# Query and key factors computed per chunk inside the attention stage, with the diagonal key block last

## The diff under test

The second stage is gone. The projection stage also makes the softplus of the clocks and the maximum of the positions per chunk, and stores positions, gates and clocks to DRAM. The attention stage does the two units of chunk 0 before its first scores, and those of chunk c+1 while chunk c is attended: the exponential of the positions on ScalarE, sums, divisors, reciprocal and scaling on VectorE, factors and the split on GpSimd. VectorE does one piece after the masks of each head group, whose diagonal key block now comes last. The products leave PSUM undivided; the sums of a chunk go to DRAM, are inverted as one tile in the next chunk, spread back by 16 loads, and multiplied in. The rings of key tiles and of exponentials are one buffer shorter. v is written by ScalarE straight into the layout that the products read. New waits, loads and stores of SyncE stand in its program between the loads of one head group and those of the next.

```diff
...
+                dve.wait_ge(s_wr, USES * c + 2)
+                clocks = gx[:, KT * CH:].rearrange("p (t h) -> p t h", h=H)
+                v.tensor_tensor(clocks, clocks, clockb[:, :].rearrange("p (a h) -> p a h", a=1).to_broadcast([P, TPC, H]),
+                                ALU.add).then_inc(s_clk, 1)
...
+                dve.wait_ge(s_rt, BACK * c)
+                step(v.tensor_scalar(gd[:, :], ga[:, :], 1.0, -1.0, ALU.add, ALU.add))
+                step(v.tensor_tensor(gd[:, :], ga[:, :], gd[:, :], ALU.subtract))
+                step(v.tensor_tensor(gd[:, :], gd[:, :], gl[:, :], ALU.add))
+                v.scalar_tensor_tensor(out=gd[:, :], in0=gx[:, :], scalar=0.0, in1=gd[:, :],
+                                       op0=ALU.max, op1=ALU.add).then_inc(s_softclk, 1)
+                dve.wait_ge(s_softclk, c + 1)
...
+                dve.wait_ge(s_wr, USES * c + 2 + KT)
+                v.tensor_reduce(keep["pmax"][:, :, bass.ds(c, 1)].rearrange("p m a -> p (m a)"), px[:, :, :], AX.X,
+                                ALU.max).then_inc(s_pmax, 1)
...
             def body(c, before, after):
+                act.wait_ge(s_softclk, c)
+                for use in range(2):
+                    act.wait_ge(s_w, USES * c + use + 1)
+                    lo = KT * CH + use * 2 * H
+                    s.activation(gx[:, lo:lo + 2 * H], ps_w[:, use, 0:2 * H], ACT.Copy).then_inc(s_wr, 1)
+                act.wait_ge(s_pmax, c)
+                act.wait_ge(s_ptout, 16 * c)
                 for m in range(KT):
-                    act.wait_ge(s_w, USES * c + m + 1)
-                    s.activation(keep["pt"][:, m, bass.ds(c * CH, CH)], ps_w[:, m % 2, :], ACT.Identity,
+                    use = 2 + m
+                    act.wait_ge(s_w, USES * c + use + 1)
+                    s.activation(px[:, m, :], ps_w[:, use % 2, :], ACT.Identity,
...
-def stack_phase(nc, a, keep):
...
-    SLOTS = [(n, k) for n, (c, g) in enumerate(GROUPS) for k in (c, *range(c))]
+    SLOTS = [(n, k) for n, (c, g) in enumerate(GROUPS) for k in (*range(c), c)]
     STEPS = [(n, s, j) for s, (n, k) in enumerate(SLOTS) for j in range(TPC)]
-    SRING, KRING, ERING, LAG = 3, 5, 4, 2
+    SRING, KRING, ERING, LAG = 3, 4, 3, 2
...
+            def load_unit(c, m):
+                if c:
+                    sp.wait_ge(s_pe, KT * (c - 1) + m + 1)
+                sp.dma_start(pt[m][:, :], pt_dram[m, c]).then_inc(s_pt[m], 16)
+                if c:
+                    sp.wait_ge(s_rec, KT * (c - 1) + m + 1)
+                    sp.wait_ge(s_full, KT * (c - 1) + m + 1)
+                sp.dma_start(clk[m][:, :], clk_dram[m, c]).then_inc(s_in[m], 16)
+                sp.dma_start(gt[m][:, :], gt_dram[m, c]).then_inc(s_in[m], 16)
+                sp.dma_start(qk[m][:, :, :], qkt[m, c]).then_inc(s_in[m], 16)
+            def store_unit(c, m):
+                sp.wait_ge(s_high, KT * c + m + 1)
+                for w in range(2):
+                    for r in HIGH[w]:
+                        sp.dma_start(rows_out[w, r, m, c], high[:, w, :].bitcast(F32)).then_inc(s_rows[m], 16)
+                sp.wait_ge(s_low, KT * c + m + 1)
+                for w in range(2):
+                    for r in LOW[w]:
+                        sp.dma_start(rows_out[w, r, m, c], low[:, w, :].bitcast(F32)).then_inc(s_rows[m], 16)
...
+            def load_denominators(c):
+                for i in range(2):
+                    sp.wait_ge(s_att[i], 32 * GH * NG // 2 * (c + 1))
+                sp.dma_start(den[:, :], a["den"][c].rearrange("h (b n) -> (h b) n", b=BLOCKS)).then_inc(s_den, 16)
+            def spread_denominators(c):
+                sp.wait_ge(s_rden, c + 1)
+                sp.dma_start(a["rden"][c].rearrange("h (b n) -> (h b) n", b=BLOCKS), den[:, :]).then_inc(s_rdenout, 16)
+                sp.wait_ge(s_rdenout, 16 * (c + 1))
+                if c:
+                    sp.wait_ge(s_norm, c)
+                for h in range(H):
+                    lo = h % (H // KT) * DH
+                    sp.dma_start(rdenb[lo:lo + DH, h // (H // KT), :],
+                                 a["rden"][c, h:h + 1, :].to_broadcast([DH, CH])).then_inc(s_rdenb, 16)
+            for m in range(KT):
+                load_unit(0, m)
+            sp.dma_start(causal[:, :], a["causal"]).then_inc(s_const, 16)
+            for m in range(KT):
+                store_unit(0, m)
+            load_unit(1, 0)
+            for n, (c, g) in enumerate(GROUPS):
+                if g % 2 == 0:
+                    sp.wait_ge(s_rows[g // 2], 16 * STORES * (c + 1))
+                if n >= 2:
+                    sp.wait_ge(s_st, PAIRS * (ends[n - 2] + 1))
+                load(qs[n % 2], 0, g, c, s_q[n % 2])
+                for s, (of, k) in enumerate(SLOTS):
+                    if of == n:
+                        if s >= KRING:
+                            sp.wait_ge(s_st, PAIRS * TPC * (s - KRING + 1))
+                        load(ks[s % KRING], 1, g, k, s_k[s % KRING])
+                if n >= 2:
+                    store_sums(n - 2)
+                if g == 0:
+                    if c:
+                        store_unit(c, 1)
+                    if c + 1 < NCH:
+                        load_unit(c + 1, 1)
+                if g == 1 and c:
+                    load_denominators(c - 1)
+                if g == 2:
+                    if c:
+                        spread_denominators(c - 1)
+                    if c + 1 < NCH:
+                        store_unit(c + 1, 0)
+                    if c + 2 < NCH:
+                        load_unit(c + 2, 0)
...
+            def numerator(c, m):
+                u = KT * c + m
+                pool.wait_ge(s_div, u + 1)
+                g_.tensor_tensor(gt[m][:, :], gt[m][:, :], ge8[m][:, :], ALU.mult).then_inc(s_num, 1)
+            def factors(c, m):
+                u = KT * c + m
+                pool.wait_ge(s_rec, u + 1)
+                pool.wait_ge(s_num, u + 1)
+                pool.wait_ge(s_full, u)
+                g_.tensor_tensor(fac[:, 0, :], gt[m][:, :], rec[m][:, :], ALU.mult).then_inc(s_rge, 1)
+                pool.wait_ge(s_rge, 2 * u + 1)
+                g_.tensor_tensor(rec[m][:, :], rec[m][:, :], pcs8[m][:, :], ALU.mult).then_inc(s_rge, 1)
+                pool.wait_ge(s_rge, 2 * u + 2)
+                g_.tensor_tensor(fac[:, 1, :], rec[m][:, :], pexp[m][:, :], ALU.mult).then_inc(s_fac, 1)
+            def parts(c, m):
+                u = KT * c + m
+                pool.wait_ge(s_full, u + 1)
+                if u:
+                    before = u - 1
+                    pool.wait_ge(s_rows[before % KT], 16 * STORES * (before // KT + 1))
+                g_.tensor_copy(high[:, :, :], full[:, :, :]).then_inc(s_high, 1)
+                pool.wait_ge(s_high, u + 1)
+                g_.tensor_tensor(low[:, :, :], full[:, :, :], high[:, :, :].bitcast(F32), ALU.subtract).then_inc(s_low, 1)
+            for m in range(KT):
+                numerator(0, m)
+                factors(0, m)
+                parts(0, m)
+            for c, g in GROUPS:
+                if c + 1 < NCH:
+                    if g == 0:
+                        numerator(c + 1, 0)
+                        factors(c + 1, 0)
+                    if g == 1:
+                        parts(c + 1, 0)
+                        numerator(c + 1, 1)
+                    if g == 2:
+                        factors(c + 1, 1)
+                    if g == 3:
+                        parts(c + 1, 1)
...
+            def positions(c, m):
+                u = KT * c + m
+                act.wait_ge(s_pt[m], 16 * (c + 1))
+                act.wait_ge(s_fac, u - 1 if u > 1 else 0)
+                s.activation(pexp[m][:, :], pt[m][:, :], ACT.Exp, bias=npmax[:, m:m + 1]).then_inc(s_pe, 1)
...
+                if on_diagonal(step) and j == TPC - 1 and g < KT and c + 1 < NCH:
+                    positions(c + 1, g)
...
+            def sums(c, m):
+                u = KT * c + m
+                dve.wait_ge(s_pe, u + 1)
+                dve.wait_ge(s_in[m], 48 * (c + 1))
+                v.tensor_tensor(pexp[m][:, :], pexp[m][:, :], clk[m][:, :], ALU.mult).then_inc(s_pexp, 1)
+                dve.wait_ge(s_pexp, u + 1)
+                dve.wait_ge(s_carry, u)
+                dve.wait_ge(s_div, u)
+                v.tensor_tensor_scan(pcs[:, :], ones1[:, :].to_broadcast([P, CH]), pexp[m][:, :], pcarry[:, m:m + 1],
+                                     ALU.mult, ALU.add).then_inc(s_scan, 1)
+            def divisors(c, m):
+                u = KT * c + m
+                dve.wait_ge(s_scan, u + 1)
+                dve.wait_ge(s_fac, u - 1 if u > 1 else 0)
+                v.tensor_copy(pcarry[:, m:m + 1], pcs[:, CH - 1:CH]).then_inc(s_carry, 1)
+                v.tensor_scalar(pcs8[m][:, :], pcs[:, :], 1e-8, 1.0 / QSCALE, ALU.add, ALU.mult)
+                v.tensor_scalar(ge8[m][:, :], gt[m][:, :], 1e-8, None, ALU.add).then_inc(s_div, 1)
```

(214 more changed lines are left out.)

321 lines of the change are left out of this document (57 added, 264 removed).

## What the kernel has to compute

```python
x1, h1 = layernorm(x), ln1(layernorm(x))            # T = 4096 tokens, D = 256, 16 heads of 16
q, k = rope(l2norm(h1 @ Wq)), rope(l2norm(h1 @ Wk)); v = h1 @ Wv
clock = softplus(h1 @ clock_w + clock_b)            # one number per token and head
gcp = exp(clip(cumsum(-softplus(h1 @ gate_w + gate_b)), -60, 50))
q, k = q * gcp, k / (gcp + 1e-8)
p = h1 @ p_w + p_b
p_exp = exp(p - max_over_tokens(p)) * clock
p_cs = cumsum(p_exp)
q, k = q / (p_cs + 1e-8), k * p_exp
att = softmax(causal(q @ k.T / 4)) @ v              # per head, all 4096 x 4096 pairs below the diagonal
x = x + layernorm(mlp_block(att))                   # then a sparse mixture of 32 experts, top 6
```

## Baseline

| what | value |
|---|---|
| median of 3 runs | 2644.16 us (2643.33 to 2644.59) |
| the profiled execution | 2642.24 us, span 2640.6 us |
| TensorE busy | 2055.0 us (78%) |
| ScalarE busy | 1505.1 us (57%) |
| VectorE busy | 1144.9 us (43%) |
| GpSimd busy | 765.7 us (29%) |
| mean granted TensorE clock | 0.884 |

### Profiler output for the unedited kernel

The page is one execution under the profiler, slowest core; times in us unless marked ns, Lnnn a source line. Parts: engine busy times, 40 slices in busy tenths (PEclk is TensorE's granted clock), DMA queues, the critical chain, the costliest instruction groups (busy, mean ns, idle before and its releaser), DMA issues. The chain is left out here.

```text
span 2640.6 us, 37611 instructions
## 1 busy us (share of the span) xinstructions
PE 2055.0 (78%) x11670; PEld 1097.2 (42%) x11671; DVE 1144.9 (43%) x2172; ACT 1505.1 (57%) x1919; POOL 765.7 (29%) x574
## 2 busy tenths in 40 slices
PE   5666200079999999999999976777674999999980
PEld 2434100023332233222222224455443888888870
DVE  5888677655322222112111102344434555555553
ACT  3555311159999999999999961221221444444430
POOL 2444266410000000000000002232322677777764
PEclk9888655559999999999999988888886999999995
DMA  3111155534333322222222221010101333232314
GB/s 69 64 64 56 40 169 170 174 84 102 87 82 72 76 70 69 70 63 74 66 62 63 68 69 47 32 40 32 56 16 42 92 93 92 91 93 90 95 61 126
DMA packets 122577, 203.09 MB, mean 77 GB/s; under 512 B 22385, under 2 KB 46193, under 8 KB 122482
## 3 DMA queue, kind: packets, MB, share of 16 engines
q1 hardware_dynamic: 111730, 180.83, 24.8%
q10 hardware_dynamic: 8448, 12.58, 1.3%
q0 software_dynamic: 2304, 8.39, 0.9%
HBM read 147.23 MB, written 46.14 MB: 73 GB/s over the span
## 5 line engine op out<-in xcount | busy, mean ns | idle before, releaser
L893 ACT ACTIVATE ex<-ps_s 128x1024 f32<-128x1024 f32 (+3 forms) x1152 | 984.5, 1133 | 64.7 <-DVE ps_s L956 51.3
L926 PE MATMUL ps_o<-ex,vx 128*32 128x512 f32 (+3 forms) x4608 | 582.7, 578 | 0.4 <-ACT ex L893 0.4
L909 PE MATMUL ps_s<-qs,ks 48*128 48x512 f32 (+3 forms) x2304 | 502.4, 480 | 62.2 <-DMA ks<-rows_scratch 39.9
L909 PEld LDWEIGHTS ps_s<-qs,ks 48*128 48x128 f32 x2304 | 215.4, 187 | 627.0 <-ACT ex L893 454.0
L956 DVE TENSOR_TENSOR ps_s<-ps_s,causal 128x256 f32<-128x256 f32 x256 | 102.5, 430 | 732.5 <-PE ps_s L909 732.5
L1148 POOL DMA_DIRECT2D xc<-in_x x1 | 0.9, 948 | 1033.2 <-POOLq L794 1033.2
L1697 DVE SCALAR_TENSOR_TENSOR y<-ps_yy,comb,y 128x256 f32 x480 | 199.1, 477 | 153.0 <-issue 149.4
L1629 POOL TENSOR_TENSOR wl<-raw,wh 128x768 fp32r<-128x768 f32 x122 | 226.2, 1854 | 24.0 <-ACT wh L1604 23.9
L1635 POOL TENSOR_TENSOR hlo<-hh,hhi 128x512 fp32r<-128x512 f32 x120 | 155.9, 1300 | 143.8 <-ACT hhi L1615 143.8
L1611 ACT ACTIVATE sg<-ps_g 128x512 f32<-128x512 f32 x120 | 71.9, 599 | 185.3 <-PE ps_u L1649 185.3
L663 PE MATMUL ps_ct<-ident,stage 128*128 128x128 f32 x64 | 17.8, 434 | 176.8 <-POOL stage L626 176.8
(11 more groups left out here) (196 smaller groups left out, 3087.4 us busy)
## 6 DMA issues: line engine op xcount, KB each, us to landing
ks<-rows_scratch SPq DMA_DIRECT2D x288, 192.0 KB, 3.4
raw<-in_experts_w SPq DMA_DIRECT2D x122, 384.0 KB, 3.0
rows_scratch<-high SPq DMA_DIRECT2D x64, 256.0 KB
qs<-rows_scratch SPq DMA_DIRECT2D x64, 192.0 KB, 4.3
qkt_scratch<-qkt ACTq DMA_DIRECT2D x8, 1024.0 KB, 4.2
qk_in<-qkt_scratch SPq DMA_DIRECT2D x16, 512.0 KB, 4.0
rows_scratch<-low SPq DMA_DIRECT2D x32, 256.0 KB
xin<-in_x SPq DMA_DIRECT2D x8, 512.0 KB, 4.6
```

Source lines behind the costliest of these rows:

```text
L893: s.activation(ex[step % ERING][:, 2 * p:2 * p + 2, off:], ps_s[u % SRING][:, :, off:], ACT.Exp, scale=DH ** -0.5 / QSCALE).then_inc(s_ex, 1)
L909: ins = t_.matmul(ps_s[u % SRING][:, i, off:], ks[s % KRING][lo:lo + SROWS, p, j * P:(j + 1) * P], qs[n % 2][lo:lo + SROWS, p, off:], star ...
L926: ins = t_.matmul(ps_o[n % 2][h * VW:(h + 1) * VW, off:], vx[:, kb, head, :], ex[step % ERING][:, h, off:], start=opens(step), stop=closes ...
```

## A guess before measuring

Attention was taken as bound by TensorE and ScalarE, both 98 to 99% busy, with VectorE and GpSimd work fitting beside it. With 249 us added and 170 removed, it predicted 2715 us, range 2640 to 2785.

## Measured

Change in run time: +6.6%.

The kernel became slower: 2816.3 us (median of 4 runs, 2812.37 to 2825.77) against 2644.38 us, a ratio of 1.0656 (95% interval 1.0629 to 1.0683). The direction was forecast, the size was not: 172 us more, where 71 were predicted, and above the top of the stated range (2785 us). The profiled execution has a span of 2815.3 us, against 2640.6.

The account below looks back on a forecast made before the run.

Parts of the forecast that it names:

- Removing the second stage: Second stage, 305 to 530 us: its 225 us go, an estimated 55 us of chunk 0 stays exposed, saving 170 us.
- The stall of the fourth head group: Attention, chunks 1 to 7: fourth group's loads wait behind inverted sums in SyncE; 28 us each, about 26 unhidden, 170 in seven.
- the six stores: Part of each fourth-group stall: SyncE issues six stores at 0.63 us, taken as 4 us.
- the unit loads: Part of each fourth-group stall: SyncE issues four unit loads before the queries and keys, taken as 2 us.
- The projection: Projection stage: positions now wait for a maximum on VectorE, adding 25 us.
- Chunk 0: Attention, chunk 0: its head groups are too short to hide the next units, adding 15 us.
- ScalarE's exponentials: Attention: exponentials put on the already busy ScalarE add 10 us.
- the low clock after stalls: Attention, after the seven stalls: restarting at the low clock (0.50 after idling) adds another 15 us.
- the tail: A longer tail adds 14 us.
- The sum: Whole kernel: 249 us added against 170 removed; predicted 2715 us, with slower given 0.79.
- The rival that the added work and traffic as such eat the gain: Rival in the both-moves run: work and traffic cost what the second stage saved, 2760 to 2816 us; no chance given.

## Afterwards

### Why the prediction was right on the direction and wrong on the size

The main cause of the slowdown is a wait in SyncE's program. From chunk 1 on, the loads of the fourth head group stand behind SyncE's wait for the inverted sums of the last chunk, and VectorE makes these only after the third group's last mask. TensorE idled 16 to 35 us at seven places, 214.7 us in all, more than the 169 us that the removed stage gave back. With the inversion moved one head group earlier and SyncE's program untouched, the kernel took 2671.3 us instead of 2816.3, and the seven waits fell to 67.0 us: 145 of the 172 us. The second cause, worth 45 us, lies in the projection.

- Removing the second stage was said to save 170 us, with about 55 us left exposed for chunk 0. Right: 226.2 us became 57.1, so 169.1.
- The stall of the fourth head group was predicted as a mechanism and priced at 28 us, 26 of them unhidden, 170 in seven. The mechanism is shown; this term was sized too low, by 45 us in all. In chunk 4 VectorE's part took 4.3 us (4.5 predicted), the store of the inverted sums and its landing 1.5 (2.5), the 16 loads 7.3 (9), the six stores 6.8 (4), the unit loads 3.4 (2), and from the first query's issue to the first product it was 9.8 us (6): 33 us instead of 28, and nothing of it was hidden. What was too low are the six stores, the unit loads and above all the end: 2.75 MB of stores and loads were issued just before the queries and keys (six of 256 KB, three of 256 and one of 512 KB), from 994.8 us to the first product the DMA engines were busy for 90% or more, and in the median queries land after 6.3 us in the new kernel, 4.3 in the old.
- The projection was said to lose 25 us, because positions wait for a maximum on VectorE. This step failed twice, in its size and in its wait. The loss is 66.3 us, and the maximum alone is not its cause: with the maximum taken earlier the kernel took 2822.8 us, no less than 2816.3. What counts is that the clocks are written into the tail of a tile that the softplus of the chunk before still reads. Their copies hold both PSUM banks (the buffers that these products are written to) until then, so TensorE no longer makes the next position and gate products ahead (it waited 39.5 us for these copies), and VectorE waits 50.7 us for the squares (the input of the norms of q and k) where it waited 11.8. With the clocks in a tile of their own and the maximum early, the projection ended 44 us sooner and the kernel took 2770.9 us. Whether the late maximum would cost something beside the new tile was not run. The remaining 22 us are not taken apart by a run; candidates are the wider softplus (four instructions, each 0.03 to 0.06 us longer), the 1.2 us maximum in each of eight chunks, and the stores to await at its end (9.8 us from ScalarE's last store of q and k to the next stage's first load, 4.7 before).
- Chunk 0 was to cost 15 us more, ScalarE's exponentials 10, the low clock after stalls 15, the tail 14. The score stretch grew by 265.6 us; less the seven stalls this leaves 51. Three further waits for keys, one each in chunks 0, 1 and 2, make 28.6 us, against 3.0 us before; 14 exponentials of 0.72 us make 10; the rest, some 15 us by subtraction, fits the low clock: in the 10 us behind each of the five stalls that were looked at the granted clock was 0.50 to 0.59, at or near the lower of its two levels (1.2 of 2.4 GHz), and ScalarE was busy 7.2 to 7.7 us instead of 9.9. The tail grew by 12.2 us. These terms were about right in sum: 54 predicted, 63 measured.
- The sum, 249 added against 170 removed, gave 79 us more, so 2723 us; the 2715 that were predicted are 8 below it. Measured were 172. The stalls' 45 us and the projection's 41 are most of the difference. They are of two kinds: the stall was seen, and the issues and landings in it were priced too low; in the projection the wait that counts was not seen.
- The rival that the added work and traffic as such eat the gain is refuted for the larger part. With both orders repaired and all work kept, the kernel took 2621.1 us against 2646.0. Of the 67 us that remain at the fourth groups with the earlier inversion, 54 lie in chunks 1 to 3, where SyncE's issues take longer than a short head group; there that rival still holds as an explanation. In chunks 4 and 5 (12 us) SyncE starts late, since the last keys of the third group wait for room in the shorter ring of key tiles. Both were read from the trace and not tested by a run.

A program of SyncE is one line of waits and issues: SyncE stood 173.2 us in all before the stores of the inverted sums, and 12.4 us with the earlier inversion. The Trainium skill ("DMA: Bandwidth & Descriptors", section "Anatomy of one DMA — SWDGE (gpsimd) path") notes that DMA engines do not wait on semaphores, any semaphore wait happens on the issuing sequencer before dispatch. The section is about transfers that GpSimd issues; this trace agrees for those of SyncE, by the same 173.2 and 12.4 us.

### What to carry to other kernels

When work moves from a stage of its own into a stage that is full, list for each queue what will stand behind each new wait, first of all the loads of the next block, and place a producer one block earlier than its consumer's queue reaches it (here that was worth 145 us). When a value gets a place inside a tile that others still read, its writer takes on their wait, and so does all that shares the writer's buffers: a small tile of its own (here 64 columns) was part of an edit worth 45 us. Undo one wait and keep the work, to learn whether work or order costs the time.

### What the runs showed of the hardware that was not expected

A load of 32 KB took SyncE 0.42 us to issue, as much as one of 192 KB (0.43); 16 of them cost 7.3 us of its time. The stores of the low parts took 0.69 us to issue before and 1.53 us in the median after.

VectorE's short scaling of a sum tile, 0.42 us in all 16 cases before, took 0.42 us in eight cases after and 2.31 to 2.36 us in the other eight, the second unit of each chunk (tile views, before and after):

```profile
L714 DVE TENSOR_SCALAR pcs<-pcs x16: 416/418/418, 322.5 to 500.4; 128x512 f32<-128x512 f32 x16
```

```profile
L916 DVE TENSOR_SCALAR pcs<-pcs x16: 416/1364/2361, 380.6 to 1349.2; 128x512 f32<-128x512 f32 x16
```

In the case at 393.4 us it lasted 2.31 us and ended 0.3 us after a GpSimd subtraction that ran from 392.3 to 395.4. The Trainium skill ("SBUF — State Buffer", section "Who interferes with whom") states that the two engines share one port pair, held for a whole instruction, and that such scalings can take it; this case agrees, though no run separates them. This case stands before the first scores, in the serial work of chunk 0, where its 1.9 us add to the chain; beside attention VectorE has idle time for the others (6.1 us busy of 60 in the steady state).
